# Marks over the limit go from ScalarE to GpSimd, and the first tile's lower half is copied from its score bank

## The chip, the cores and the metric

The kernel runs on one core of a Trainium2 chip. The metric is the device time of one execution in microseconds, the median of several. The core has a TensorE (matrix products, PE in the profile, its weight loads PEld), a VectorE (DVE), a ScalarE (ACT) and a GpSimd (POOL), each with its own instruction stream; semaphores order them. TensorE writes PSUM banks; the others work on SBUF, and VectorE and ScalarE also read the banks.

## What is computed

Eight sequences of 1024 rows and 256 columns go through an attention block and a second attention block without a mask. The first block holds nearly all that matters here: for 16 heads of 64 columns, each row keeps only its 64 largest causal scores.

```python
scores = jnp.einsum('bhqd,bhkd->bhqk', q, k) / np.sqrt(DHEAD)
scores = jnp.where(causal_mask[None, None], NEG_INF, scores)
topk_vals, _ = jax.lax.top_k(scores, TOP_K)          # TOP_K = 64
threshold = topk_vals[..., -1:]
scores = jnp.where(scores < threshold, NEG_INF, scores)
weights = jax.nn.softmax(scores, axis=-1)
out = jnp.einsum('bhqk,bhkd->bhqd', weights, v)
```

The second block is an attention of 16 small heads with the scores transposed, two normalisations and a gelu. The change doesn't touch it.

## The kernel before

The eight batches run in a loop, each on its own. In a batch the 16 heads j follow one another, and a head's 1024 rows are eight tiles of 128 rows; tile i has (i + 1) x 128 columns, since the scores are causal. Tile 0 is called first tile (`FIRST` = 1 is the number of the next), and its rows 64 to 127 are the only ones of it that lose scores. Tiles 1 to 7 find their threshold, the 64th largest score, by guessing.

How a threshold is found. From the mean and variance of a sample VectorE makes a first guess (L1042), ScalarE counts how many scores lie over it by Sign with an accumulator (`count`, L697), VectorE corrects (second guess, L1066), ScalarE counts again, VectorE corrects once more (third guess, L1080), and this last guess is the limit. Then the scores over the limit are taken out into a copy of the tile called `rest`, and VectorE reads the 16 largest of what is left (`take_window`, L1111: a MAX8, a MATCH_REPLACE8, a MAX8 per tile). ScalarE's third count tells which of the 16 is the 64th (`choose`, L1122). Rows for which none fits are counted over TensorE (`flags`), and if there is one, VectorE searches that tile by hand (`search_again`, L1162). Then `probabilities` (L1188) drops the exponentials under the threshold, a SCALAR_TENSOR_TENSOR with two SBUF inputs per tile.

Who takes the scores over the limit out. Tile 1: GpSimd, by a mark (`mark_first`, L883: over the limit gives -3e38, else 0) and an add. Tiles 2 to 7: ScalarE computes Relu(2^27 x (score - limit)) into `rest` (`lift_over`, L714), and GpSimd subtracts that from the scores (`take_off`, L890). The factor needs `lift`, 2^27 times the guess (L1105), beside `limit` (L1107), and since the subtraction leaves no usable number where the threshold is not positive, `choose` also requires a positive threshold (L1143, L1145).

The first tile is sorted in full: `first_tiles` (L1002) takes eight rounds of MAX8 over `firsts`, in which the lower halves of the first tiles of two heads lie one above the other, so it runs once per two heads. `set_aside` (L995) copies the lower half there, from SBUF.

The order of the work around the change is written out by hand, per engine. VectorE, from L1228, for iteration j: variances of head j, window of tile 1 of head j - 1, first guess of j, windows 2 to 4, rotations of queries or keys (`rotate`), second guess, windows 5 to 7, choose for j - 1, third guess of j, output of an earlier head group (`add_out`, L1207, every fourth head), flags, output of head j - 2 (`take_out`), and then alternately a tile's probabilities for j - 1, the taking of a tile's scores from PSUM for j + 1 (`take_scores`, L985) and its sample's statistics. Ahead of the last two tiles' scores lies `first_tiles` for even j, `set_aside` alone for odd j. ScalarE: square root for the spread, first count, evictions of the turned probabilities of j - 2, second count, exponentials of j - 1, `lift_over` of j, third count. GpSimd: adds of the rotations, then marks and subtracts of head j. TensorE: flags, scores of j + 1 through two score banks (each is freed by VectorE's taking), turning the probabilities, early projections, products with the values, now and then the output projection.

Of the kernel before, what the change touches and what calls it, by code (L numbers as in the profile page):

```python
# [56 lines left out]
LIFT = 2.0 ** 27  # L57
# [76 lines left out]
def build(nc, x_d, w1_d, wo1_d, wqk2_d, wv2_d, wo2_d, wff_d, trig_d, ident_d, mask_d, search_d, out_d):  # L134
    with ExitStack() as ctx:
        def sb(name, shape, dt=F32):
            return ctx.enter_context(nc.sbuf_tensor(name, shape, dt))
# [47 lines left out]
        limit = sb("limit", [P, 2])  # L185
        lift = sb("lift", [P, 2, ST])
# [30 lines left out]
        LIFTED = slice(FIRST + 1, ST)  # L217
# [56 lines left out]
        mark_ready = sem("mark_ready")  # L274
        limit_ready = sem("limit_ready")
        lift_ready = sem("lift_ready")
# [389 lines left out]
        def _(act):  # L666
# [13 lines left out]
            with act.Fori(0, B) as b:  # L680
# [33 lines left out]
                def lift_over(j):  # L714
                    act.wait_ge(lift_ready, per_head(b, j) + 1)
                    act.wait_ge(topz_done, b * (HEADS * LATER) + (j * LATER + TOPZ0))
                    for i in range(FIRST + 1, ST):
                        nc.scalar.activation(tile(rest, i), xs(j, i), ACT.Relu, bias=lift[:, j % 2, i:i + 1],  # L718
                                             scale=LIFT).then_inc(over_ready, 1)


# [22 lines left out]
                for j in range(HEADS + 2):  # L744
# [16 lines left out]
                    if j < HEADS:  # L761
                        lift_over(j)
                        count(j, 2)
# [75 lines left out]
        def _(pool):  # L839
# [5 lines left out]
            with pool.Fori(0, B) as b:  # L845
# [37 lines left out]
                def mark_first(j):  # L883
                    nc.gpsimd.tensor_scalar(tile(rest, FIRST), xs(j, FIRST), limit[:, j % 2:j % 2 + 1], REMOVED,  # L884
                                            ALU.is_gt, ALU.mult).then_inc(mark_ready, 1)
                    pool.wait_ge(mark_ready, per_head(b, j) + 1)
                    nc.gpsimd.tensor_tensor(tile(rest, FIRST), tile(rest, FIRST), xs(j, FIRST),
                                            ALU.add).then_inc(z_done, 1)

                def take_off(j, some):  # L890
                    for i in some:
                        n = j * (LATER - 1) + i - FIRST - 1
                        pool.wait_ge(over_ready, b * (HEADS * (LATER - 1)) + (n + 1))
                        nc.gpsimd.tensor_tensor(tile(rest, i), xs(j, i), tile(rest, i),  # L894
                                                ALU.subtract).then_inc(z_done, 1)

                add_ropes(R_USES[:4], acc_copied)
                for j in range(HEADS):
# [7 lines left out]
                    mark_first(j)  # L906
                    take_off(j, range(FIRST + 1, ST))
# [492 lines left out]
```

## Time and profile before

| | before |
|---|---|
| median of 3 runs | 9952.11 us (9942.56 to 9954.87) |
| the profiled execution | 9962.16 us, its span 9960.4 us |
| mean granted TensorE clock | 0.786 |
| VectorE busy | 76% of the span |
| TensorE, ScalarE busy | 64%, 61% |
| GpSimd busy | 23% |

Most of each batch is its 16 heads. Busy time is an average over both blocks; what a change in the heads is worth is read from the heads' own stretches. Where an instruction waits for a port, its time in the profile includes that wait. Lines are those of the kernel above.

### The profile page before, as it was taken

The page shows a single profiled execution, that of the slowest core. Times are in us where ns is not written, and L with a number is a line of the kernel's source. Part 1 is how long each engine was busy: PE and PEld are TensorE (multiplying, and loading weights), DVE is VectorE, ACT ScalarE, POOL GpSimd, SP SyncE. Part 2 cuts the span into 40 slices and gives each one's busy share as a digit, 9 for nine tenths or more (in the row PEclk, how much of TensorE's full clock was granted, in tenths as well). Part 3 has the DMA queues.
Part 4 walks back from the last instruction along what each step waited for, and adds up shares of the span by engine and source line. Part 5 has one row for each costly group of instructions (what it writes and reads, how often), then busy time and mean ns, then how long its engine had stood idle before and what let it go on. Part 6 is the DMA issues. An engine that isn't in the chain of part 4 may idle for free. (4 is left out here: it accounts for less than half of the span.)

```text
span 9960.4 us, 118118 instructions
## 1 busy us (share of the span) xinstructions
PE 6379.5 (64%) x30080; PEld 3879.7 (39%) x30080; DVE 7548.3 (76%) x17492; ACT 6028.8 (61%) x11888; POOL 2246.9 (23%) x1615
## 2 busy tenths in 40 slices
PE   5665766566666575566756657566675666666666
PEld 3444244341444423344234442344423444144441
DVE  7886678766788667788758887588776887678876
ACT  4665666556566565556646666465665665656656
POOL 2331033210223102222022320232202331032310
PEclk7787878678778787777877779777787787877778
DMA  0001100001000110000100001000010000100001
GB/s 24 5 5 41 43 4 9 2 36 48 4 5 5 42 41 4 5 5 2 68 17 5 5 2 68 17 5 5 2 68 17 5 6 26 55 6 5 5 20 54
DMA packets 99505, 198.41 MB, mean 20 GB/s; under 512 B 7552, under 2 KB 24320, under 8 KB 98560
## 3 DMA queue, kind: packets, MB, share of 16 engines
q1 hardware_dynamic: 98688, 189.50, 5.4%
q8 instruction: 270, 4.42, 0.2%
q14 instruction: 547, 4.48, 0.1%
HBM read 113.98 MB, written 75.50 MB: 19 GB/s over the span
## 5 line engine op out<-in xcount | busy, mean ns | idle before, releaser
L703 ACT ACTIVATE sign<-big,guess 128x256 bf16<-128x256 f32 (+6 forms) x2688 | 2188.7, 820 | 237.7 <-DVE guess L1052 224.2
L483 PE MATMUL banks<-kT,qT 128*128 128x512 f32 (+3 forms) x3072 | 1527.8, 630 | 895.8 <-DVE big L990 678.6
L516 PE MATMUL banks<-v,probT 128*128 128x64 f32 x9216 | 1322.5, 298 | 629.4 <-ACT probT L730 629.4
L894 POOL TENSOR_TENSOR big<-big 128x384 f32<-128x384 f32 (+5 forms) x768 | 1544.3, 2045 | 340.2 <-ACT big L718 340.2
L516 PEld LDWEIGHTS banks<-v,probT 128*128 128x128 f32 x9216 | 1294.8, 219 | 699.7 <-ACT probT L730 492.9
L1313 DVE TENSOR_REDUCE nmax<-banks 128x1 f32<-128x1024 f32 x1024 | 1216.1, 1215 | 294.5 <-PE banks L613 287.8
L800 ACT ACTIVATE big<-banks,nmax 128x1024 f32<-128x1024 f32 x1024 | 1128.8, 1114 | 232.6 <-PE banks L626 186.5
L483 PEld LDWEIGHTS banks<-kT,qT 128*128 128x128 f32 x3072 | 629.3, 238 | 1524.0 <-DVE big L990 859.9
L730 ACT ACTIVATE probT<-banks 128x512 f32<-128x512 f32 (+3 forms) x1536 | 687.5, 487 | 774.8 <-PE banks L503 773.7
L1190 DVE SCALAR_TENSOR_TENSOR big<-big,thr 128x128 f32<-128x128 f32 (+7 forms) x1024 | 1087.8, 1069 | 84.3 <-ACT big L710 45.0
L443 PE MATMUL banks<-xnT,w 128*128 128x512 f32 x1536 | 823.7, 698 | 422.9 <-DVE big L990 415.4
L747 ACT ACTIVATE spread<-mean_var 128x7 f32<-128x7 f32 x128 | 26.8, 210 | 1709.5 <-DVEq L1039 1709.5
L613 PE MATMUL banks<-big 128*128 128x512 bf16 x2048 | 652.5, 409 | 456.0 <-ACT big L800 236.9
L990 DVE TENSOR_SCALAR_CACHE_REDUCE big<-banks 128x128 f32<-128x128 f32 (+7 forms) x1024 | 768.3, 750 | 120.5 <-PE banks L486 115.5
L503 PE MATMUL banks<-ident,big 128*128 128x128 f32 x4608 | 813.0, 318 | 71.5 <-DVE big L1190 71.5
L884 POOL TENSOR_SCALAR big<-big,limit 128x256 f32<-128x256 f32 x128 | 146.5, 1144 | 2933.2 <-DVE limit L1107 2933.2
L1115 DVE MAX8 window<-big 128x8 f32<-128x256 f32 (+6 forms) x896 | 731.8, 817 | 69.5 <-DVE mean_var L1036 39.1
L1119 DVE MAX8 window<-big 128x8 f32<-128x256 f32 (+6 forms) x896 | 741.9, 828 | 30.9
L1117 DVE MATCH_REPLACE8 big<-window,big 128x256 f32<-128x256 f32 (+6 forms) x896 | 724.9, 809 | 0.0
L503 PEld LDWEIGHTS banks<-ident,big 128*128 128x128 f32 x4608 | 666.1, 179 | 115.0 <-DVE big L1190 90.1
L710 ACT ACTIVATE big<-big,nbias 128x128 f32<-128x128 f32 (+7 forms) x1024 | 696.4, 764 | 1.4
L718 ACT ACTIVATE big<-big,lift 128x384 f32<-128x384 f32 (+5 forms) x768 | 606.6, 871 | 118.1 <-DVE lift L1105 118.1
(128 smaller groups left out, 8138.3 us busy)
## 6 DMA issues: line engine op xcount, KB each, us to landing
q_stack<-big SPq DMA_DIRECT2D x128, 256.0 KB, 2.6
k_stack<-big SPq DMA_DIRECT2D x128, 256.0 KB, 3.0
big<-q_stack SPq DMA_DIRECT2D x128, 256.0 KB
big<-k_stack SPq DMA_DIRECT2D x128, 256.0 KB
w<-in_w SPq DMA_DIRECT2D x32, 832.0 KB, 4.5
x_in<-in_x SPq DMA_DIRECT2D x8, 1024.0 KB, 7.7
wo<-in_wo SPq DMA_DIRECT2D x32, 256.0 KB, 2.7
out<-acc SPq DMA_DIRECT2D x8, 1024.0 KB, 5.4
```

The lines of the kernel that those rows point to most:

```text
L443: last = nc.tensor.matmul(score[s_slot(*use)][:, m * HALF:(m + 1) * HALF], w1[:, c, w:w + P], xnT[:, c, n * HALF:(n + 1) * HALF], start=(c ...
L483: nc.tensor.matmul(score[s_slot(*use)][:, a:e], qT[:, h // 2, i * P:(i + 1) * P], kT[:, h % 2, a:e], start=True, stop=(e < n))
L503: last = nc.tensor.transpose(turn[t_slot(*use)][:, (m % 4) * P:(m % 4 + 1) * P], tile(expo, i)[:, m * P:(m + 1) * P], ident[:, :])
L516: last = nc.tensor.matmul(pv[j % 2][:, i * DH:(i + 1) * DH], probT[:, i % 2, m, :], v1[:, j // GH % 2, m, :], start=(m == 0), stop=(m == i))
L703: nc.scalar.activation(sign[:, n % 2, 0:(i + 1) * P], xs(j, i), ACT.Sign, bias=guess[:, j % 2, m, i:i + 1], accum_out=signs[:, j % 2, m, i ...
L800: nc.scalar.activation(exp2[:, t % EXPS, :], score2[t % RING2][:, :], ACT.Exp, bias=nmax2[:, t:t + 1], accum_out=sum2[:, t:t + 1]).then_in ...
L894: nc.gpsimd.tensor_tensor(tile(rest, i), xs(j, i), tile(rest, i), ALU.subtract).then_inc(z_done, 1)
L990: nc.vector.tensor_scalar(xs(j, i), score[s_slot(*use)][:, 0:(i + 1) * P], 1.0, None, ALU.mult, ALU.max, accum_out=rowmax[:, j % 2, i:i + ...
L1115: nc.vector.max(window[:, i - FIRST, 0:8], r).then_inc(vec_step, 1)
L1119: nc.vector.max(window[:, i - FIRST, 8:16], r).then_inc(topz_done, 1)
L1190: nc.vector.scalar_tensor_tensor(out=tile(expo, i), in0=xs(j, i), scalar=thr[:, j % 2, i:i + 1], in1=tile(expo, i), op0=ALU.is_ge, op1=ALU ...
L1313: nc.vector.tensor_reduce(nmax2[:, t:t + 1], score2[t % RING2][:, :], AX.X, ALU.max, negate=True).then_inc(nmax2_ready, 1)
```

## The change

All marks go to GpSimd: `take_off` now does for each of tiles 1 to 7 what `mark_first` did for tile 1, a mark and an add, and `lift_over`, `lift`, and the test for a positive threshold go. The reduction that gives the thresholds stays in `choose`, but behind the one that makes the flags. The copy of the first tile's lower half moves: VectorE reads it from the score bank right behind the instruction that takes tile 0's scores, and it is the copy that frees the bank.

```diff
-                def lift_over(j):
-                    act.wait_ge(lift_ready, per_head(b, j) + 1)
-                    act.wait_ge(topz_done, b * (HEADS * LATER) + (j * LATER + TOPZ0))
-                    for i in range(FIRST + 1, ST):
-                        nc.scalar.activation(tile(rest, i), xs(j, i), ACT.Relu, bias=lift[:, j % 2, i:i + 1],
-                                             scale=LIFT).then_inc(over_ready, 1)
...
                     if j < HEADS:
-                        lift_over(j)
                         count(j, 2)
...
-                def mark_first(j):
...
                 def take_off(j, some):
                     for i in some:
-                        n = j * (LATER - 1) + i - FIRST - 1
-                        pool.wait_ge(over_ready, b * (HEADS * (LATER - 1)) + (n + 1))
-                        nc.gpsimd.tensor_tensor(tile(rest, i), xs(j, i), tile(rest, i),
-                                                ALU.subtract).then_inc(z_done, 1)
+                        n = j * LATER + i - FIRST
+                        nc.gpsimd.tensor_scalar(tile(rest, i), xs(j, i), limit[:, j % 2, i:i + 1], REMOVED,
+                                                ALU.is_gt, ALU.mult).then_inc(over_ready, 1)
+                        pool.wait_ge(over_ready, b * (HEADS * LATER) + (n + 1))
+                        nc.gpsimd.tensor_tensor(tile(rest, i), tile(rest, i), xs(j, i),
+                                                ALU.add).then_inc(z_done, 1)
...
-                    nc.vector.tensor_scalar(xs(j, i), score[s_slot(*use)][:, 0:(i + 1) * P], 1.0, None, ALU.mult,
-                                            ALU.max, accum_out=rowmax[:, j % 2, i:i + 1]).then_inc(
-                                                freed[s_slot(*use)], 1)
-
-
-                def set_aside(j):
-                    taken(j, 0)
-                    nc.vector.tensor_copy(firsts[j % 2 * TOPK:(j % 2 + 1) * TOPK, :],
-                                          xs(j, 0)[TOPK:P, :]).then_inc(vec_step, 1)
-                    return step()
+                    op = nc.vector.tensor_scalar(xs(j, i), score[s_slot(*use)][:, 0:(i + 1) * P], 1.0, None, ALU.mult,
+                                                 ALU.max, accum_out=rowmax[:, j % 2, i:i + 1])
+                    if i > 0:
+                        op.then_inc(freed[s_slot(*use)], 1)
+                    else:
+                        nc.vector.tensor_copy(firsts[j % 2 * TOPK:(j % 2 + 1) * TOPK, :],
+                                              score[s_slot(*use)][TOPK:P, 0:P]).then_inc(freed[s_slot(*use)], 1)
...
                     dve.wait_ge(guess_ready, b * (HEADS * COUNTS) + (j * COUNTS + COUNTS))
-                    nc.vector.tensor_scalar(lift[:, p, LIFTED], guess[:, p, 2, LIFTED], LIFT, None,
-                                            ALU.mult).then_inc(lift_ready, 1)
-                    nc.vector.tensor_scalar(limit[:, p:p + 1], guess[:, p, 2, LT][:, 0:1], -1.0, None,
+                    nc.vector.tensor_scalar(limit[:, p, LT], guess[:, p, 2, LT], -1.0, None,
                                             ALU.mult).then_inc(limit_ready, 1)
...
                     nc.vector.tensor_reduce(picks[:, LT], pick[:, :, :], AX.X, ALU.add).then_inc(vec_step, 1)
-                    step()
-                    dve.wait_ge(vec_step, at)
-                    nc.vector.tensor_reduce(thr[:, p, LT], picked[:, :, :], AX.X, ALU.add).then_inc(vec_step, 1)
-                    dve.wait_ge(vec_step, step())
-                    nc.vector.scalar_tensor_tensor(out=picks[:, LIFTED], in0=thr[:, p, LIFTED], scalar=0.0,
-                                                   in1=picks[:, LIFTED], op0=ALU.is_gt,
-                                                   op1=ALU.mult).then_inc(vec_step, 1)
...
                     nc.vector.tensor_reduce(good[:, 0:1], good[:, LT], AX.X, ALU.add).then_inc(good_ready, 1)
-                    return steps[0]
+                    nc.vector.tensor_reduce(thr[:, p, LT], picked[:, :, :], AX.X, ALU.add).then_inc(vec_step, 1)
+                    return step()
...
-                                if i == ST - 1 and j % 2 == 1:
-                                    set_aside(j + 1)
```

## Rows read from the trace of the kernel before

**Rows 1.** The page, busy us, share of the span and instructions of each engine.

```profile
PE 6379.5 (64%) x30080; PEld 3879.7 (39%) x30080; DVE 7548.3 (76%) x17492; ACT 6028.8 (61%) x11888; POOL 2246.9 (23%) x1615
```

**Rows 2.** Windows: steps 2, 3; us, busy PE, PEld, DVE, ACT, POOL, clock, DMA.

```profile
2640.40:2692.80 52.40, 33.51 (x158) 21.16 (x158) 49.02 (x134) 37.03 (x75) 19.99 (x12) 0.83 0.00 1
2692.80:2745.60 52.80, 39.40 (x174) 32.19 (x174) 41.13 (x107) 33.99 (x70) 15.30 (x8) 0.66 0.00 1
```

**Rows 3.** Waits of VectorE: us in total, times, longest us.

```profile
DVE acc L1216 <- PE banks L547: 308.1, 64, 7.8
DVE excess L1060 <- ACT sign L703: 303.3, 58, 9.4
...
DVE big L990 <- PE banks L486: 115.5, 255, 2.4
...
DVE window L1115 <- POOL big L887: 14.8, 8, 1.9
```

**Rows 4.** The page, costliest groups: busy, mean ns, idle before.

```profile
L718 ACT ACTIVATE big<-big,lift 128x384 f32<-128x384 f32 (+5 forms) x768 | 606.6, 871 | 118.1 <-DVE lift L1105 118.1
```

**Rows 5.** Groups by shape, GpSimd, 2554 to 2570, first head of a batch.

```profile
L894 POOL TENSOR_TENSOR big<-big 128x1024 f32<-128x1024 f32 x1 | 2.3, 2347 | 0.0
...
L884 POOL TENSOR_SCALAR big<-big,limit 128x256 f32<-128x256 f32 x1 | 1.1, 1148 | 21.3 <-DVE limit L1107 21.3
...
L887 POOL TENSOR_TENSOR big<-big 128x256 f32<-128x256 f32 x1 | 0.7, 727 | 0.1
```

**Rows 6.** Timelines of VectorE: limits and last tiles' windows; start, us.

```profile
2729.15 1.21 DVE L1115 MAX8 window<-big 128x8 f32<-128x1024 f32 x1
...
8367.72 0.15 DVE L1107 TENSOR_SCALAR limit<-guess 128x1 f32<-128x1 f32 x1
...
8390.15 1.21 DVE L1115 MAX8 window<-big 128x8 f32<-128x1024 f32 x1
...
2554.47 0.15 DVE L1107 TENSOR_SCALAR limit<-guess 128x1 f32<-128x1 f32 x1
...
2580.41 1.21 DVE L1115 MAX8 window<-big 128x8 f32<-128x1024 f32 x1
```

**Rows 7.** Timeline of step 3, VectorE and GpSimd.

```profile
2693.09 1.14 POOL L884 TENSOR_SCALAR big<-big,limit 128x256 f32<-128x256 f32 x1 [11.55 <-DVE limit L1107]
2693.68 0.34 DVE L1190 SCALAR_TENSOR_TENSOR big<-big,thr 128x128 f32<-128x128 f32 x1
...
2694.31 0.73 POOL L887 TENSOR_TENSOR big<-big 128x256 f32<-128x256 f32 x1
2694.71 0.61 DVE L1190 SCALAR_TENSOR_TENSOR big<-big,thr 128x256 f32<-128x256 f32 x1 [0.67 <-ACT big L710]
...
2703.39 6.22 POOL L894 TENSOR_TENSOR big<-big 128x896 f32<-128x896 f32 x2
...
2707.45 2.24 DVE L997 COPY firsts<-big 64x128 f32<-64x128 f32 x1
```

**Rows 8.** Windows, L1190 alone: undisturbed, then steps 1, 2, 3, 10.

```profile
8398.00:8405.00 7.00, 6.08 (x16) 0.51 0.01 4
2587.60:2640.40 52.80, 10.99 (x16) 0.76 0.00 1
2640.40:2692.80 52.40, 8.22 (x16) 0.83 0.00 1
2692.80:2745.60 52.80, 9.04 (x16) 0.66 0.00 1
3088.10:3151.50 63.40, 9.48 (x16) 0.82 0.02 5
```

**Rows 9.** Single lines: ns min/median/max, first and last start.

```profile
L997 DVE COPY firsts<-big x128: 222/1981/2248, 56.5 to 9580.6; 64x128 f32<-64x128 f32 x128
...
L1069 DVE TENSOR_SCALAR change<-excess x128: 170/172/1242, 64.6 to 9599.2; 128x7 f32<-128x7 f32 x128
...
L1173 DVE COPY work<-big x14: 360/972/1836, 170.9 to 9330.3; 128x1024 f32<-128x1024 f32 x6, 128x768 f32<-128x768 f32 x2, 128x896 f32<-128x896 f32 x2, 128x640 f32<-128x640 f32 x2
```

More of the change, by code:

```diff
@@ L56 @@
 DAMPED = 0.85
-LIFT = 2.0 ** 27
 WINDOW = 16
@@ L184, in build @@
         found = sb("found", [1, ST], mybir.dt.int32)
-        limit = sb("limit", [P, 2])
-        lift = sb("lift", [P, 2, ST])
+        limit = sb("limit", [P, 2, ST])
         thr = sb("thr", [P, 2, ST])
@@ L216, in build @@
         LT = slice(FIRST, ST)
-        LIFTED = slice(FIRST + 1, ST)
         quantile, inv_density, half_aim, rank0 = [search[:, n * ST:(n + 1) * ST] for n in range(4)]
@@ L273, in build @@
         over_ready = sem("over_ready")
-        mark_ready = sem("mark_ready")
         limit_ready = sem("limit_ready")
-        lift_ready = sem("lift_ready")
         z_done = sem("z_done")
@@ L881, in taken_off @@
                     hold(pool)
-                def mark_first(j):
[L884 to L888, printed above, removed]
                 def take_off(j, some):
                     for i in some:
-                        n = j * (LATER - 1) + i - FIRST - 1
-                        pool.wait_ge(over_ready, b * (HEADS * (LATER - 1)) + (n + 1))
-                        nc.gpsimd.tensor_tensor(tile(rest, i), xs(j, i), tile(rest, i),
-                                                ALU.subtract).then_inc(z_done, 1)
+                        n = j * LATER + i - FIRST
[4 more added lines that the diff above has]
+                                                ALU.add).then_inc(z_done, 1)
                 add_ropes(R_USES[:4], acc_copied)
@@ L905, in _ @@
                     hold(pool)
-                    mark_first(j)
-                    take_off(j, range(FIRST + 1, ST))
+                    take_off(j, range(FIRST, ST))
                 pool.wait_ge(raw_ready, b * (N_RAW + 2) + N_RAW + 2)
@@ L989, in take_scores @@
                     dve.wait_ge(filled, s_use(b, *use) + 1)
-                    nc.vector.tensor_scalar(xs(j, i), score[s_slot(*use)][:, 0:(i + 1) * P], 1.0, None, ALU.mult,
-                                            ALU.max, accum_out=rowmax[:, j % 2, i:i + 1]).then_inc(
-                                                freed[s_slot(*use)], 1)
-                def set_aside(j):
-                    taken(j, 0)
-                    nc.vector.tensor_copy(firsts[j % 2 * TOPK:(j % 2 + 1) * TOPK, :],
-                                          xs(j, 0)[TOPK:P, :]).then_inc(vec_step, 1)
-                    return step()
+                    op = nc.vector.tensor_scalar(xs(j, i), score[s_slot(*use)][:, 0:(i + 1) * P], 1.0, None, ALU.mult,
[5 more added lines that the diff above has]
+                                              score[s_slot(*use)][TOPK:P, 0:P]).then_inc(freed[s_slot(*use)], 1)
                 def first_tiles(j):
                     w = work[:, 0:P]
-                    dve.wait_ge(vec_step, set_aside(j + 1))
+                    taken(j + 1, 0)
+                    hold(dve)
                     nc.vector.max(top8[:, 0, :], firsts[:, :]).then_inc(vec_step, 1)
@@ L1225, in _ @@
                         take_moments(0, i - 1)
-                set_aside(0)
                 take_moments(0, ST - 1)
```

## The prediction

> **What bounds the kernel now.** I read the engine totals first: VectorE is the busiest, 7548 of 9960 us, GpSimd the idlest, 2247 [rows 1]. Then the stages. I call the time from one limit (end of L1107 of head j, T0) to the next step j. Step 2 takes 52.4 us, with VectorE busy for 49.0: even steps also carry the first tiles. Step 3 takes 52.8 with 41.1 busy, at a granted clock of 0.66 against 0.83 [rows 2]. So VectorE sets the pace of the even steps. In the odd ones it waits, and the list of waits says for what: 303 us in 58 waits of L1060 for ScalarE's counts; besides, 308 us of L1216 for TensorE's output products, 115 us of L990 for scores, and only 15 us for GpSimd, 8 times 1.9 us, once per batch [rows 3]. That last line matters most: GpSimd is almost never late today, with six marks of seven made on ScalarE.
>
> The count that L1060 waits for follows, on ScalarE, the evictions of the turned probabilities, and these follow TensorE and the first guess; all of it starts from the probabilities, scores and variances that VectorE does right after T0. Time gained there counts in both kinds of step. Time gained later (second guess, choose) counts only where L1060 doesn't wait.
>
> **What ScalarE gives up.** 768 Relus, 607 us [rows 4], 4.7 us per head. They lie between the exponentials and the third count, whose result is wanted only by choose, a whole windows stage later. I price this at nothing; it is felt only in the first head of a batch, below.
>
> **What GpSimd takes on.** Today: one mark of 256 columns, 1148 ns, and seven adds or subtracts, from 727 ns (256 columns) to 2347 ns (1024) where nobody disturbs them, five sizes between [rows 5]. They fit 0.19 us + 2.11 ns per column. Marks of 384 to 1024 columns are nowhere in the trace. With the add's fixed 0.19 us the one mark gives 3.74 ns per column; with no fixed part 4.48; with the add's slope, 2.11 ns over 0.6 us. Seven marks (4480 columns) then cost 18.1, 20.1 or 13.7 us. I take 18.1, since fixed parts of one engine should be alike. With adds of 10.8 us in all, 0.08 us from each mark to its add (2694.23 to 2694.31 [rows 7]) and 0.3 us at the start, the tiles are ready at T0 + 2.2, 4.9, 8.4, 12.6, 17.5, 23.2 and 29.7 us (bounds of the last 25.3 and 31.7).
>
> **Where that is late.** In step 3, of the shortest kind, the last tile's first window instruction starts at 2729.15, the limit ended at 2692.8: T0 + 36.3 [rows 2, 6]. So it is hidden in ordinary steps, with some 5 us to spare; if the cover were gone, each us late would cost a us. It is gone twice per batch. Behind the last head's limit there are no scores left to take: limit at 8367.87, last window at 8390.15, T0 + 22.3 [rows 6]. The chain, held up about 1 us by the probabilities, has that tile at 30.7: 8.4 us late, less 0.3 for the shorter choose, and all behind it is serial (flags, probabilities, values, output): +8.1. The first head has no probabilities ahead of its windows: limit at 2554.62, last window at 2580.41, T0 + 25.8 [rows 6]. ScalarE's freed 4.7 us bring the next head's spread forward, but then tiles five, six and seven are waited for; the last starts at 29.7, +3.6 after choose. Eight batches: 8 x 11.7 = 94 us lost (10 to 125 with the bounds of the marks).
>
> **The port.** The mark L884 ran from 2693.09 to 2694.23, and the 128x128 probability L1190 inside it took 0.34 us; the add L887, 2694.31 to 2695.04, held the next L1190, issued at 2694.71, until its end: 0.61 us. The copy L997 took 2.24 us, until the subtracts ended at 2709.61 [rows 7]. So an add on GpSimd shuts out a two-input instruction and a copy on VectorE; the mark doesn't shut out the two-input one.
>
> What this costs now: a head's probabilities are 6.1 us undisturbed and 11.0, 8.2, 9.0 and 9.5 us in steps 1, 2, 3 and 10 [rows 8]. L997 has 222 ns at best and 1981 in the median [rows 9]. After the change, from T0 + 4 to 14, where the probabilities run, GpSimd no longer adds back to back but spends two thirds of its time in marks. Laying the chain above beside step 3, I find three delays, 0.35, 1.15 and 0.3 us: 1.8 instead of 3.0.
>
> **The copy.** L997 goes; VectorE reads 64x128 from the score bank right behind L990 instead. Nearest rows: L1107, the smallest instruction, 0.15 us [rows 6], L997 undisturbed 0.22, the 128x128 probability 0.34; I take 0.22, bounds 0.15 and 0.34. It frees the bank 0.2 us later, and TensorE's third score tile waits for that. L990 waits 0.9 us per head for scores already [rows 3]; a faster VectorE waits more: I add 0.5.
>
> **Small instructions.** GpSimd stays at work until T0 + 30, so nbias (L1031), L1016 and the guesses now meet adds of 1.8 to 2.3 us. L1069, 170 ns alone and 1242 behind an add of the rotation [rows 9], shows what that is. One meeting in three, half an add each: 0.3 us for one instruction or a group of them. Two small instructions (L1145 with its wait, L1105) go, 0.28 us by L1107's 0.15 each, in the eight steps per batch in which L1060 doesn't wait.
>
> **Sum.** Odd steps 3 to 13: copy -2.0 + 0.2, probabilities -1.2, bank and scores +0.7, nbias +0.3 (later ones lie ahead of L1060's wait): -2.0 each. Step 1, whose copy meets nothing: probabilities -3.1, copy 0, +0.7, +0.3: -2.0 too (I round down). Steps 2, 4, 8, 12: copy -1.8 + 0.2, probabilities -0.4 (scores counted in), three small groups +1.0: -1.0. Steps 6, 10, 14 wait for L1216 first and meet the chain's later, longer half: 9.5 to 8.3, -1.2. Per batch 7 x 2 + 4 x 1 + 3 x 1.2 + 8 x 0.28 = 23.8, in eight 191 us. 14 searches by hand (L1173 [rows 9]) already push the stretch beyond GpSimd's work; those steps lose their 1.8: 25 us. Gain 166, loss 94: -72 us. The profiled execution took 9962 us, 2 beyond its span and 10 above the median: 9962 - 72 - 10 = 9880. Own range, with half to 1.3 times the gain and the bounds of the loss: 9785 to 9985.
>
> **Rivals.** (A) Slower: the mark does hold the port against VectorE's copies and plain scalar instructions; no row shows such a meeting. Place: L1016 and L1031, which in steps 2, 4, 8 and 12 fall into the marks of 896 and 1024 columns (3.5 and 4.0 us). Half a mark each, and an add slipping in between the two L1016, make 4 us per step; 0.7 in the odd ones. 8 x (4 x 4 + 7 x 0.7) = 167 us: 10,045. It decides from 72 us on. For it: L997 waited to the subtract's very end. Against: the mark left L1190 alone. The Trainium skill ("SBUF — State Buffer", Who interferes with whom) says that a VectorE instruction in a two-port mode, which copies and scalar instructions can enter, contends with GpSimd, and that the second to come blocks for the whole instruction. By that rule A holds; the trace agrees for subtracts (the copy's 2.24 us), and no run here shows a copy against a mark.
> (B) Slower: TensorE and ScalarE swallow what VectorE gains in odd steps. Then only the even steps' 8 x (4 + 3.6) = 61 us stand against 94, and the small meetings in odd steps cost 8 x 7 x 0.5: 10,010. For it: the 58 waits of L1060. Against: their chain begins with VectorE's variances.
> (C) The marks have a large fixed part, 13.7 us for seven or less. Then the last head loses 4 and the first gains as much; 94 us go: 9790.
> (D) The marks shut out two-input instructions as well. Each of eight probabilities then waits half an instruction of 1 to 4 us unless GpSimd is the one to wait: some 5 us in 112 steps, 10,440. The same section of the Trainium skill says that two SBUF inputs contend with any GpSimd instruction that reads SBUF. By that rule D holds; the 0.34 us inside a mark speak against it.
>
> **Chances.** Forecast 0.45 (0.33 faster, 0.09 same, 0.03 slower), A 0.25, B 0.15 (0.02 same), C 0.12, D 0.03. A measurement of this kernel tells 0.2%, 20 us, from no change. Faster 0.33 + 0.12 = 0.45; same 0.11; slower 0.03 + 0.25 + 0.13 + 0.03 = 0.44. The range goes from the forecast's and C's lower side to A with 25 us of room, 9785 to 10,070, and leaves out D, half of C and the edges.
>
> **What would show it.** Right: marks of 1024 columns at 4.0 us; L1115 waiting for GpSimd some 4 times in each first head and 4 in each last, nowhere else; the new copy near 0.2 us in every head; L1190 under 1000 us in all; L1031 and L1016 never above 2.5 us (A: up to 4); odd steps 2 us shorter at the same granted clock. Wrong: L1115 waiting in ordinary steps, L1016 or L1031 at microseconds in the median, odd steps of unchanged length.

## The result, and the profile after

| | before | after |
|---|---|---|
| median of 6 runs each | 9951.91 us (9940.75 to 9963.58) | 9885.31 us (9869.12 to 9924.78) |
| ratio | | 0.9942, 95% interval 0.9922 to 0.9961 |
| the profiled execution | 9962.16 us, span 9960.4 | 9924.78 us, span 9923.0 |
| mean granted clock | 0.786 | 0.783 |

The change is 67 us faster by the medians, 37 by the profiled executions (this one of the kernel after is the slowest of its six). Forecast was 9880. The sum came out; several of its terms did not. The two halves of the change turned out to pull against each other: the copy gains 244 us, the marks lose 70 alone and 181 on top of the copy. That the sum agrees is in good part luck, as the last part of the account shows.

The page of the kernel after: engine totals, then the groups of marks, adds and probabilities (busy us, mean ns, idle before). They answer to [rows 1, 5].

```profile
PE 6408.4 (65%) x30080; PEld 3923.7 (40%) x30080; DVE 7488.9 (75%) x17236; ACT 5430.2 (55%) x11120; POOL 4237.9 (43%) x2383
...
L872 POOL TENSOR_SCALAR big<-big,limit 128x256 f32<-128x256 f32 (+6 forms) x896 | 2356.6, 2630 | 2174.2 <-DVE limit L1083 2174.2
...
L875 POOL TENSOR_TENSOR big<-big 128x256 f32<-128x256 f32 (+6 forms) x896 | 1439.7, 1607 | 74.7
...
L1160 DVE SCALAR_TENSOR_TENSOR big<-big,thr 128x128 f32<-128x128 f32 (+7 forms) x1024 | 1005.1, 988 | 94.4 <-ACT big L705 47.5
```

ScalarE is 599 us freer and GpSimd's busy time has nearly doubled, both off the bound as foreseen. Marks take 2356.6 / 128 = 18.4 us per head, waits for the port included. VectorE, the busiest engine, loses only 59 us.

Groups by shape on GpSimd in the first head of the third batch:

```profile
L872 POOL TENSOR_SCALAR big<-big,limit 128x1024 f32<-128x1024 f32 x1 | 3.7, 3693 | 0.0
...
L872 POOL TENSOR_SCALAR big<-big,limit 128x512 f32<-128x512 f32 x1 | 2.0, 1995 | 0.0
```

Between these two, 512 columns cost 1698 ns: 3.32 ns per column, with some 0.3 us of fixed part. The forecast had 3.74 and 0.19.

Windows of the kernel after: steps 2 and 3 of the third batch, then the same two of the fourth. Columns as in [rows 2], to which they answer.

```profile
2659.30:2714.70 55.40, 39.97 (x158) 27.73 (x158) 48.35 (x131) 28.90 (x63) 34.94 (x18) 0.74 0.00 1
2714.70:2766.50 51.80, 35.85 (x174) 29.00 (x174) 41.89 (x105) 31.45 (x68) 29.96 (x14) 0.70 0.00 1
3899.90:3951.20 51.30, 35.84 (x158) 22.97 (x158) 48.35 (x131) 30.36 (x66) 34.95 (x18) 0.80 0.00 1
3951.20:3998.20 47.00, 30.27 (x174) 23.46 (x174) 41.86 (x105) 31.23 (x68) 29.96 (x14) 0.79 0.00 1
```

The same step, with the same instructions and VectorE busy for the same time, comes in two lengths, 55.4 or 51.3, 51.8 or 47.0. The granted clock goes with it. Step 2 of the third batch is even longer than before (52.4), since this step is now of the long kind; in the kernel before no step 2 was.

Waits of VectorE after (us in total, times, longest), the rows that answer to [rows 3]:

```profile
DVE acc L1186 <- PE banks L542: 309.3, 64, 8.0
...
DVE excess L1038 <- ACT sign L698: 259.3, 85, 9.4
...
DVE window L1091 <- POOL big L875: 123.9, 65, 2.7
...
DVE big L970 <- PE banks L481: 97.2, 220, 2.4
```

The wait for the counts is shorter in all but falls in 85 places instead of 58; the wait for GpSimd has grown from 14.8 us to 123.9. Where these lie, the timelines of VectorE tell. Limit and last tile's window, first the last head of the third batch, then its first head; they answer to [rows 6].

```profile
3387.03 0.17 DVE L1083 TENSOR_SCALAR limit<-guess 128x7 f32<-128x7 f32 x1
...
3417.98 1.23 DVE L1091 MAX8 window<-big 128x8 f32<-128x1024 f32 x1 [2.70 <-POOL big L875]
...
2576.59 0.17 DVE L1083 TENSOR_SCALAR limit<-guess 128x7 f32<-128x7 f32 x1
...
2605.35 1.23 DVE L1091 MAX8 window<-big 128x8 f32<-128x1024 f32 x1 [2.71 <-POOL big L875]
```

From the limit's end, that is T0 + 30.8 in the last head (22.3 before, 30.7 forecast) and T0 + 28.6 in the first (25.8 before, 29.7 forecast).

Port meetings in the same step 3 as in [rows 7], VectorE and GpSimd together:

```profile
2716.94 1.74 POOL L872 TENSOR_SCALAR big<-big,limit 128x384 f32<-128x384 f32 x1
2717.48 0.29 DVE L975 COPY firsts<-banks 64x128 f32<-64x128 f32 x1
...
2732.22 1.80 POOL L875 TENSOR_TENSOR big<-big 128x768 f32<-128x768 f32 x1
2732.50 1.55 DVE L1009 TENSOR_SCALAR nbias<-rowmax 128x8 f32<-128x8 f32 x1
```

The copy from the bank doesn't notice the mark. The small scalar instruction nbias, 0.15 us of work, stands still until the add of 768 columns ends. In step 1 of the same batch nbias falls into a mark instead, and there it is not held up; further on, the second guess meets an add and the rotations:

```profile
2627.07 2.85 POOL L872 TENSOR_SCALAR big<-big,limit 128x768 f32<-128x768 f32 x1
2628.67 0.15 DVE L1009 TENSOR_SCALAR nbias<-rowmax 128x8 f32<-128x8 f32 x1
...
2640.99 2.35 POOL L875 TENSOR_TENSOR big<-big 128x1024 f32<-128x1024 f32 x1
2641.32 2.05 DVE L1038 SCALAR_TENSOR_TENSOR excess<-signs,search 128x7 f32<-128x7 f32 x1
2643.30 2.49 POOL L858 TENSOR_TENSOR qT<-rope 128x512 f32<-128x512 f32 x2
2643.40 1.20 DVE L1047 TENSOR_SCALAR change<-excess 128x7 f32<-128x7 f32 x1
2644.63 1.19 DVE L1050 TENSOR_TENSOR change<-change,slope 128x7 f32<-128x7 f32 x1
```

Single lines after (ns min/median/max), to [rows 9]:

```profile
L975 DVE COPY firsts<-banks x128: 292/294/295, 44.5 to 9515.9; 64x128 f32<-64x128 f32 x128
L1009 DVE TENSOR_SCALAR nbias<-rowmax x128: 150/164/1558, 56.8 to 9537.5; 128x8 f32<-128x8 f32 x128
L1050 DVE TENSOR_TENSOR change<-change,slope x128: 166/1184/2244, 64.9 to 9547.0; 128x7 f32<-128x7 f32 x128
```

A ledger of VectorE's busy time in single lines over the whole span:

| what, line before and after | before, us | after, us | difference |
|---|---|---|---|
| copy, L997, L975 | 162.7 | 37.6 | -125 |
| probabilities, L1190, L1160 | 1095.4 | 1012.7 | -83 |
| nbias, L1031, L1009 | 19.7 | 86.7 | +67 |
| change by the slope, L1072, L1050 | 46.8 | 111.7 | +65 |
| excess, L1060, L1038 | 58.3 | 74.6 | +16 |
| first guess, L1045 and L1052, L1023 and L1030 | 50.6 | 71.8 | +21 |

The large instructions win 208 us, the small ones lose 169. Not all of either lies on the path that sets the time.

### The profile page after: what moved, and what is told of

Read it like the earlier page. It is cut to its first block and busy times, and to the rows that moved or that the text cites. A ratio compares the mean times of both kernels' runs of the same rounds, so it can differ in the third digit from the quotient of the medians.

```text
span 9923.0 us, 117798 instructions
## 1 busy us (share of the span) xinstructions
PE 6408.4 (65%) x30080; PEld 3923.7 (40%) x30080; DVE 7488.9 (75%) x17236; ACT 5430.2 (55%) x11120; POOL 4237.9 (43%) x2383
## 5 line engine op out<-in xcount | busy, mean ns | idle before, releaser
L872 POOL TENSOR_SCALAR big<-big,limit 128x256 f32<-128x256 f32 (+6 forms) x896 | 2356.6, 2630 | 2174.2 <-DVE limit L1083 2174.2
L478 PE MATMUL banks<-kT,qT 128*128 128x512 f32 (+3 forms) x3072 | 1502.8, 620 | 904.9 <-DVE firsts L975 550.9
L511 PE MATMUL banks<-v,probT 128*128 128x64 f32 x9216 | 1380.8, 307 | 705.2 <-ACT probT L717 705.2
L511 PEld LDWEIGHTS banks<-v,probT 128*128 128x128 f32 x9216 | 1359.5, 229 | 774.5 <-ACT probT L717 529.1
L875 POOL TENSOR_TENSOR big<-big 128x256 f32<-128x256 f32 (+6 forms) x896 | 1439.7, 1607 | 74.7
L1160 DVE SCALAR_TENSOR_TENSOR big<-big,thr 128x128 f32<-128x128 f32 (+7 forms) x1024 | 1005.1, 988 | 94.4 <-ACT big L705 47.5
L895 POOL TENSOR_TENSOR vscaled<-big,rinv 128x64 f32<-128x64 f32 x256 | 74.8, 292 | 2092.7 <-DVE rinv L1275 2092.7
L498 PE MATMUL banks<-ident,big 128*128 128x128 f32 x4608 | 863.6, 332 | 68.6 <-DVE big L1160 68.6
L1091 DVE MAX8 window<-big 128x8 f32<-128x256 f32 (+6 forms) x896 | 732.8, 818 | 174.7 <-POOL big L875 123.9
L498 PEld LDWEIGHTS banks<-ident,big 128*128 128x128 f32 x4608 | 711.5, 189 | 112.1 <-DVE big L1160 83.9
```

Of the source, the lines that this page charges most:

```text
L478: nc.tensor.matmul(score[s_slot(*use)][:, a:e], qT[:, h // 2, i * P:(i + 1) * P], kT[:, h % 2, a:e], start=True, stop=(e < n))
L498: last = nc.tensor.transpose(turn[t_slot(*use)][:, (m % 4) * P:(m % 4 + 1) * P], tile(expo, i)[:, m * P:(m + 1) * P], ident[:, :])
L511: last = nc.tensor.matmul(pv[j % 2][:, i * DH:(i + 1) * DH], probT[:, i % 2, m, :], v1[:, j // GH % 2, m, :], start=(m == 0), stop=(m == i))
L872: nc.gpsimd.tensor_scalar(tile(rest, i), xs(j, i), limit[:, j % 2, i:i + 1], REMOVED, ALU.is_gt, ALU.mult).then_inc(over_ready, 1)
L875: nc.gpsimd.tensor_tensor(tile(rest, i), tile(rest, i), xs(j, i), ALU.add).then_inc(z_done, 1)
L1160: nc.vector.scalar_tensor_tensor(out=tile(expo, i), in0=xs(j, i), scalar=thr[:, j % 2, i:i + 1], in1=tile(expo, i), op0=ALU.is_ge, op1=ALU ...
```

## The experiments

The kernel before, run beside each group, took 9948.31, 9950.21 and 9955.06 us on the three chips used (9951.91 above), so that medians may be laid side by side to some 10 us.

Theory when they were made: the copy out of the bank is the gain, the marks on GpSimd are a loss, at the ends of a batch and in small instructions that now meet adds. Rivals: the marks pay too, by the probabilities' relief, or the loss lies in the marks holding VectorE everywhere.

**Marks alone.** The change with the copy left in SBUF, at its old place behind the scores.

```diff
-                    else:
-                        nc.vector.tensor_copy(firsts[j % 2 * TOPK:(j % 2 + 1) * TOPK, :],
-                                              score[s_slot(*use)][TOPK:P, 0:P]).then_inc(freed[s_slot(*use)], 1)
+                def set_aside(j):
+                    taken(j, 0)
+                    nc.vector.tensor_copy(firsts[j % 2 * TOPK:(j % 2 + 1) * TOPK, :],
+                                          xs(j, 0)[TOPK:P, :]).then_inc(vec_step, 1)
```

> The marks move to GpSimd as in the change, but the first tile's lower half is still copied from SBUF ahead of the last two tiles' scores. Theory 1 (the copy brings the gain; the relief of the probabilities is eaten by VectorE's small instructions that now meet adds, and the two ends of a batch cost some 88 us): slower than before, 9975 to 10010 us, the copy's mean still over 0.8 us. Theory 2 (the alternation of marks and adds is the gain, the copy only a part of it): faster than before or equal, 9900 to 9950 us.

**Copy alone.** The kernel before, with only the copy from the score bank.

```diff
-                    dve.wait_ge(vec_step, set_aside(j + 1))
+                    taken(j + 1, 0)
+                    hold(dve)
...
+                    else:
+                        nc.vector.tensor_copy(firsts[j % 2 * TOPK:(j % 2 + 1) * TOPK, :],
+                                              score[s_slot(*use)][TOPK:P, 0:P]).then_inc(freed[s_slot(*use)], 1)
```

> The kernel before with the copy alone moved to the score bank; marks stay on ScalarE. Theory 1: 128 x (1.27 - 0.29) us go from VectorE, most of it on the path: 9825 to 9865 us, so faster than the whole change (9885). Theory 2: the copy's wait only moves on to the next probabilities and scores, 9900 to 9930 us, slower than the whole change.

Against the kernel before on the same chip (9948.31): marks alone 10018.05 us, ratio 1.007 (1.0056 to 1.0085); copy alone 9704.23, ratio 0.9757 (0.9741 to 0.9773). So the copy is worth 244 us and the marks cost 70, or 181 when they come on top of the copy. The copy alone came out 121 us below its expected range, the marks alone 8 us above theirs. The copy's 125 us in the ledger explain half of its worth. The other half is in steps that shrink by more than the copy: VectorE's wait for the counts falls from 303.3 to 216.1 us. Windows of steps 2 and 3, copy alone:

```profile
2610.90:2661.10 50.20, 34.65 (x158) 21.50 (x158) 47.43 (x134) 36.96 (x75) 20.01 (x12) 0.81 0.00 1
2661.10:2706.60 45.50, 30.38 (x174) 23.28 (x174) 39.11 (x106) 34.08 (x71) 15.30 (x8) 0.80 0.00 1
```

Step 3 has gone from 52.8 us at clock 0.66 [rows 2] to 45.5 at 0.80, so from the long kind to the short. To see how often this happens I sorted the ordinary steps (1 to 13 of all eight batches, without 6 and 10, in which heads are put out, and without those with a search) and counted those over 2.5 us longer than the shortest of their number, "long" below: 20 of 78 before, 17 after, 16 with the marks alone, 5 with the copy alone. In each of these 58 steps the granted clock is 0.50, the low level of 1.2 GHz, in the fifth sixth of the step, where TensorE turns most of the probabilities; ScalarE's counts then come later, and VectorE waits for them. Of the short steps of the kernels before, after and with the copy alone none has that. With the marks alone the count hides some: there the steps 3 and 9 are at the low level in every batch, the shortest 51.5 and 51.6 us long, against 47.2 and 47.3 before. For the copy alone the profiles divide the gain so: the shortest lengths of steps 1 to 14 give 8 x 22.0 = 176 us, and the time that the steps without a search took above them fell from 132 to 37 us.

**The ends of a batch.** The change, but the first and the last head's tiles 2 to 7 are lifted on ScalarE as before.

```diff
+BY_LIFT = (0, HEADS - 1)
...
+                        if j in BY_LIFT:
+                            lift_over(j)
                         count(j, 2)
...
+                        if j in BY_LIFT and i > FIRST:
+                            n = BY_LIFT.index(j) * (LATER - 1) + i - FIRST - 1
+                            pool.wait_ge(lifted, b * (len(BY_LIFT) * (LATER - 1)) + (n + 1))
+                            nc.gpsimd.tensor_tensor(tile(rest, i), xs(j, i), tile(rest, i),
+                                                    ALU.subtract).then_inc(z_done, 1)
+                            continue
```

> The change, except that in the first and the last head of a batch tiles 2 to 7 are lifted on ScalarE as before. Both theories: the waits of the windows for GpSimd (124 us in 65 waits after the change) go but for 8 of 1.9 us, the step of the first head returns from 35.5 to 33.0 us, the last window of the last head from T0 + 30.8 to 22.3: 8 x (2.5 + 8.5) = 88 us less, 9790 to 9815 us. Rival (the tail waits for TensorE's values anyway, so that the late windows cost less than they look): 9830 to 9870 us.

9788.51 us, ratio 0.9831 (0.9817 to 0.9845): 97 us less than the change, 88 expected. VectorE's wait for GpSimd is back at 14.8 us in 8 places, step 0 back at 33 us (35.5 in the change), and the stretch from the last head's limit to the first limit of the next batch 10 us shorter in the mean of seven. The ends' price is measured.

**nbias out of the way.** The change, with nbias taken just before the third guess instead of ahead of the variances.

```diff
                 def take_variances(j):
...
-                    nc.vector.tensor_scalar(nbias[:, p, :], rowmax[:, p, :], -SC1, None,
-                                            ALU.mult).then_inc(nbias_ready, 1)
...
+                        take_biases(j)
                         third_guess(j)
```

> The change, with the small scalar instruction that makes the exponentials' biases moved from ahead of the variances to ahead of the third guess, where GpSimd is idle. Theory (small instructions that meet adds on GpSimd take back part of the gain): its mean falls from 0.68 to 0.16 us, and where VectorE sets the pace or the counts wait for it that counts: 30 to 60 us less, 9825 to 9855 us. Rival (odd steps are set by TensorE and ScalarE at the granted clock): no change, 9875 to 9895 us.

9780.14 us, ratio 0.9825 (0.9811 to 0.984): 105 us less than the change, where 30 to 60 were expected. Its own line explains 66 of it (86.7 to 20.8 us). nbias after the move, in ns:

```profile
L1021 DVE TENSOR_SCALAR nbias<-rowmax x128: 159/161/173, 83.6 to 9450.5; 128x8 f32<-128x8 f32 x128
```

It meets nothing there. Two more things came with it: where nbias had met an add, the first guess no longer starts up to 1.4 us late, and of 17 long steps 13 are left.

**Is it the marks that make nbias dear?** The kernel with the copy alone, and the same move of nbias.

> A control for the late nbias: the kernel before with the copy from the bank, and nbias just before the third guess. Without marks on GpSimd nbias met nothing (151 ns in each of 128 heads), so if the 105 us came from its meetings with adds, nothing changes here: 9704, 15 either way. If the late place helps by itself, because the first guess starts one instruction earlier, this one gains as well, up to 100 us: 9600 to 9680.

9769.52 us, ratio 0.9814 (0.9795 to 0.9834), against 9704 without the move. So the move by itself gains nothing, and its gain in the change goes with the marks and adds there. That it costs 65 us here, I had not expected. The shortest step 2 is 1.1 us longer and the shortest step 3 1.9 us, and 14 steps are long instead of 5, four of them step 3. Why the clock falls there stays open.

**Source or place of the copy.** The kernel before, the copy still from SBUF but right behind tile 0's scores.

```diff
+                    if i == 0:
+                        taken(j, 0)
+                        nc.vector.tensor_copy(firsts[j % 2 * TOPK:(j % 2 + 1) * TOPK, :],
+                                              xs(j, 0)[TOPK:P, :]).then_inc(vec_step, 1)
+                        aside[0] = step()
...
-                                if i == ST - 1 and j % 2 == 1:
-                                    set_aside(j + 1)
```

> The kernel before, with the copy still from SBUF but moved right behind tile 0's scores. There GpSimd subtracts back to back, so if the source is what counts the copy waits there too, about 1 us in the mean (subtracts of 384 and 512 columns take 1.0 to 1.3 us), and the probabilities after it are no better off: of the 244 us that the copy from the bank brought a half at most, 9830 to 9950. If the place is what counts, 9704 as with the copy from the bank.

The same edit to the change.

> The changed kernel, but the lower half is copied from SBUF, at the new place right behind tile 0's scores, instead of from the score bank. If the source is what counts, the copy meets GpSimd's adds there: about 0.25 us where a mark runs or nothing, up to 1.5 us where an add does, 0.6 us in the mean, and the kernel is 128 x 0.35 = 45 us slower than the change or more, 9930 to 9980. If the place is what counts (not at the end of the scores behind the long adds, but early), the copy stays under 0.35 us in the mean and the time is the change's, 9885. If a copy waits for marks as well, its longest is above 1.5 us with a mark running.

On the kernel before: 9749.29 us, ratio 0.9792 (0.9773 to 0.9811), 201 us gained against 244 from the bank. On the change: 9765.41, ratio 0.9819 (0.9805 to 0.9833), 120 us better than from the bank. Both lie outside what was expected. In the kernel before, the early place brings 201 of the 244 us with either source. But the source is not nothing: at the same early place SBUF is 45 us worse than the bank in the one kernel and 120 better in the other. First the copy in the kernel before with the early copy, then in the change with it:

```profile
L995 DVE COPY firsts<-big x128: 222/224/2045, 41.5 to 9392.3; 64x128 f32<-64x128 f32 x128
```

```profile
L975 DVE COPY firsts<-big x128: 222/270/1808, 44.1 to 9379.2; 64x128 f32<-64x128 f32 x128
```

From SBUF it is 0.07 us shorter than from the bank where nobody disturbs it, and it begins inside a subtract or add in few heads, 29 of 128 in the one and 6 in the other; at the old place the median was 1981 ns [rows 9]. Inside marks of 384 columns it took 0.27 us, 78 times. My expectation that it would wait for subtracts about 1 us in the mean at the early place too was wrong: the mean is 0.55. Where it does begin inside an add, the source decides: from SBUF it took 1.49 us or more inside adds of 768 columns, from the bank 0.29. In the change with the early copy the probabilities' line is 72 us shorter than in the change and 11 steps are long instead of 17; what of its 120 us comes from which is not shown.

What separates the copy from the bank from the early copy from SBUF, in the kernel before, is mostly one step. Windows of step 1, copy from the bank: the whole step, then the stretches before and while TensorE turns most of the probabilities.

```profile
2564.60:2610.90 46.30, 34.04 (x158) 22.44 (x158) 43.46 (x108) 30.34 (x65) 17.31 (x10) 0.83 0.00 1
2587.80:2595.50 7.70, 3.99 (x21) 2.93 (x19) 7.53 (x13) 6.04 (x16) 1.16 (x1) 0.88 0.00 0
2595.50:2603.20 7.70, 7.70 (x66) 7.70 (x66) 7.31 (x12) 3.69 (x9) 1.39 (x2) 0.90 0.00 0
```

The same three with the early copy from SBUF:

```profile
2584.60:2638.50 53.90, 41.24 (x158) 28.65 (x158) 44.88 (x107) 31.05 (x66) 16.47 (x10) 0.72 0.00 1
2611.50:2620.50 9.00, 6.24 (x31) 6.24 (x31) 8.65 (x14) 4.76 (x12) 2.56 (x2) 0.60 0.01 2
2620.50:2629.50 9.00, 9.00 (x45) 9.00 (x45) 8.79 (x15) 2.29 (x5) 0.00 (x0) 0.50 0.00 0
```

VectorE is busy for 1.4 us more: in this step the copy from SBUF begins inside a subtract of 384 columns and takes 0.69 us instead of 0.29, and the probability behind it 1.53 instead of 0.83. The step is 7.6 us longer: TensorE gets through 45 instructions in 9 us at the low level (1.2 GHz) instead of 66 in 7.7 us mostly at the high one (2.4 GHz). It is so in all eight batches. The shortest lengths of the steps 2 to 14 lie within 0.4 us of each other in the two kernels. 8 x 7.6 = 61 us, and besides 10 steps are long instead of 5; the kernels lie 45 us apart by their medians, 88 by the profiles. That the clock makes the step long fits these rows; no run held the clock fixed, so this is not shown apart from what else moves.

**Do times add up here?** The change, the lower half copied from the bank a second time into a tile that nobody reads.

```diff
+                                              score[s_slot(*use)][TOPK:P, 0:P]).then_inc(vec_step, 1)
+                        step()
+                        nc.vector.tensor_copy(again[:, :],
                                               score[s_slot(*use)][TOPK:P, 0:P]).then_inc(freed[s_slot(*use)], 1)
```

> The change, and the lower half copied from the bank a second time into a tile that nobody reads. If times add up, this costs 0.29 us in each of 128 heads: 9885 + 37 = 9922. If the place in time at which things meet GpSimd and at which TensorE's clock falls decides more than the instruction itself, the result is off that sum by over 40 us, either way: under 9880 or over 9960, with another number of long steps among the steps 2 and 3.

9970.7 us, ratio 1.0019 (0.9999 to 1.0039): 85 us for 37 us of work. nbias, 0.3 us later:

```profile
L1013 DVE TENSOR_SCALAR nbias<-rowmax x128: 154/1143/1559, 52.1 to 9562.3; 128x8 f32<-128x8 f32 x128
```

Its sum is 117.6 us instead of 86.7: the 22 that passed inside marks of 768 columns now meet the add behind them. The line that multiplies the change by the slope (L1050, here L1054) went from 111.7 to 138.5 in the same way. The probabilities rose by 24 us, while L1038 and the first guess fell by 46. The profiles lie only 21 us apart, as the one here is the fastest of its six and the one of the change the slowest, so the lines can't be laid against the 85 us one by one. They do show that an instruction costs here, beside its own time, what it moves into or out of GpSimd's adds.

**All mends together.** The change with the ends lifted and nbias late; then also with the early copy from SBUF; and the copy alone once more, for comparison on the second one's chip.

> Both mends at once: the changed kernel with the first and the last head of a batch lifted on ScalarE, and with nbias taken just before the third guess. If the ends (97 us) and nbias (105 us) are separate costs they add: 9885 - 202 = 9683, and even the copy alone (9704) is reached although GpSimd makes the marks of 14 heads of 16. If both mends mostly buy the same thing, the clock of the same odd steps, they overlap: 9730 to 9780. NBias stays near 160 ns in all heads, waits for GpSimd's tiles are gone.

> The change with all that helped it: the ends lifted on ScalarE, nbias late, and the lower half copied from SBUF right behind tile 0's scores. If the 120 us by which that source beat the bank are a cost of their own (the bank is free 0.3 us earlier), they add: 9710 - 120 = 9590. If they were other meetings of nbias and of the probabilities with GpSimd and fewer steps at the low clock, which the two mends have already removed, nothing is added: 9690 to 9730.

> The kernel before with the copy from the bank alone, once more, to stand beside the change with all mends on one chip: 9704, 15 either way. If the mended change is faster than this by over 20 us, marks on GpSimd are worth having; if it is slower or the same, the copy is all there is to have.

Ends and nbias: 9709.91 us, ratio 0.9769 (0.9754 to 0.9785). With the early copy: 9716.94, ratio 0.9767 (0.9748 to 0.9785). Copy alone: 9716.5, ratio 0.9762 (0.9746 to 0.9779). The two mends add up nearly in full (175 of 202 us). The early copy's 120 us do not come on top of them; with it alone 11 steps were long, with the two mends 11, with all three 15. Against the copy alone, the 672 marks that GpSimd then makes beyond the 128 it always made bring nothing and cost nothing that can be told. But the kernel of the control, with the copy and the same late nbias and the Relus on ScalarE, took 9769.52 us: against that one they bring 60. So what the marks are worth by themselves hangs on where nbias lies, and these runs don't settle it. The copy alone beats the kernel before and the change, with the smallest edit.

## Why the prediction was right in sum, step by step

**ScalarE freed: nothing.** Not contradicted, but not shown apart either. ScalarE is 599 us less busy, and with both costs mended the kernel is where the copy alone is, though 60 us below the copy with the late nbias.

**The marks' time and the ends.** 18.1 us per head were forecast for marks that nothing disturbs, 18.4 measured with their waits. The shortest of each size make 16.9, with 3.7 us for 1024 columns instead of 4.0 and a larger fixed part, and 1.5 us pass in waiting: two errors that cancel. The loss at the ends, 94 us, was measured at 97 by taking it away, and rival C, in which it is nothing, falls. Of it the last head gave +8.5 us per batch (forecast 8.1) and the first +2.5 (forecast 3.6).

**The port.** That an add on GpSimd shuts out a two-input instruction and a copy on VectorE, and a mark not the two-input one, held with few exceptions (below). Rival A, that a mark holds up copies and scalar instructions, falls: nbias took 0.15 us in each of the 22 marks of 768 columns that it met, and L1016 (now L994) 147 to 151 ns everywhere, 56 times inside a mark. The Trainium skill ("SBUF — State Buffer", Who interferes with whom) says that copies and scalar instructions can enter a two-port mode, which blocks against GpSimd for a whole instruction; the adds agree (1.55 us for nbias), the marks in those 22 places don't. Rival D falls with the probabilities, whose sum went down, 1095.4 to 1012.7 us. The lines named as signs agreed in part: L1160 has 1005 us where under 1000 was asked for, L1031 (now L1009) never exceeds 1.56, and the 65 waits for GpSimd all lie in first and last heads, five in each first and three or four in each last. But odd steps at the same clock were to be 2 us shorter, and some were not (below).

**The copy.** 0.22 us were taken, 0.29 measured, in marks, adds and idle alike. This is one of the two terms that failed. By its own working it was worth 1.8 us in six odd steps and 1.6 in four even ones, 8 x (6 x 1.8 + 4 x 1.6) = 138 us, or 98 less the 0.7 for bank and scores in seven odd steps. Its run alone gave 244 us, 1.9 us in each of the 128 heads, although its line shrank by 0.98. The forecast had no term for what an earlier start of the counts does to the long steps.

**Small instructions.** The other term that failed, a loss taken too small as the copy's gain was. "One meeting in three, half an add each", 0.3 us per instruction or group, makes 0.3 us in the odd steps and 1.0 in four even ones, 8 x (7 x 0.3 + 4 x 1.0) = 49 us. The ledger has 169, though not all of it on the path. A meeting is no lottery here: with an order written out by hand nbias meets one of two adds in 56 of 128 heads, that of 768 columns in 28 and that of 896 in 28, and waits for most of it, 1.0 to 1.4 us. And L1038, L1047 and L1050 each meet the next add in turn, as the rows of step 1 show: 2.05, 1.20 and 1.19 us one behind the other.

**The steps.** Both odd steps that the forecast worked with, 1 and 3 of the third batch [rows 2, 8], were of the long kind, 52.8 us each where the shortest of their numbers took 47.1 and 47.2; and 159 of the 303 us that VectorE waited for counts [rows 3] lay in the 20 long steps. So over half of the waiting that it took for the odd steps' own went with the low level of the clock. Shortest length of each step number before and after, against -2.0 for the odd ones: steps 3, 7, 11 and 13 -2.3 to -3.2; steps 1, 5 and 9 only -0.1 to -0.4. In step 1 the probabilities fell by more than the 3.1 us of the forecast, from 10.99 us [rows 8] to

```profile
2612.20:2659.30 47.10, 6.92 (x16) 0.79 0.00 1
```

(windows of the probabilities alone, step 1 of the kernel after). These 4.1 us were lost again in the same step: 2.7 in the three instructions just named, which took 0.36, 1.21 and 0.17 us in that step before, and 1.4 in the first guess (L1023 and L1030, 0.79 and 0.94 instead of 0.15 and 0.17). This one step 1 still fell from 52.8 to 47.1, being no longer long; in the five batches in which it was short before, it stayed at 47.1.

That is what rival B would have looked like, but not by its mechanism: GpSimd took the gain, not TensorE. In steps 1, 5 and 9 GpSimd goes from its last add straight into the rotations' adds, and L1050, the multiplication by the slope, ends with the second of these, at T0 + 33.3 to 33.6, whether L1038 began at T0 + 28.9 or at 30.8. It ends there with nbias out of the way too, and the shortest of these steps stay at 46.9 us. With the copy alone that multiplication ends at T0 + 31.3 to 32.5. The forecast had found GpSimd's chain covered by some 5 us in ordinary steps; that held for the windows, which wait for its results, and not for small instructions, which wait until its adds end. It had also put the later ones at nothing in odd steps, "ahead of L1060's wait".

Even steps 2, 4, 8 and 12: -0.8 to -1.0, forecast -1.0. Steps 6 and 10: -2.4 and -2.7, step 14 -0.7, forecast -1.2 each. In sum 20.9 us per batch, 167 in eight, where 191 less 25 for searches stood. That this agrees to 1 us is luck: the copy's gain and the small instructions' loss were both taken too small by some 100 us, and the two cancel.

**Where 167 less 88 and the 37 us between the profiles part.** 8 x (8.5 + 2.5) = 88 us of loss leave 79. The steps 1 to 14 took 15 us more above their shortest lengths than before, and those with a search by hand 20 more. That leaves 44, and 7 are not traced. The forecast had set its odd steps "at the same granted clock" and not asked how many would be at which. Its own range, 9785 to 9985, was narrower than its bounds of gain and loss taken together, which give 9746 to 9994; the result lies inside both.

## What to carry to other kernels

Ask of every instruction on the path which GpSimd instruction will run beside it after the change, by its place in a fixed order, and not by an average: in this kernel a 0.15 us instruction waited 1.4 us in the same place head after head. A chain that is covered as far as others wait for its results is not covered where they wait for its adds to end. When a change has two halves, price and run each alone; here one half was worth 244 us, the other cost 181 on top of it, and the whole looked like a small success. Where a step comes in two lengths at two levels of the clock, count the steps of each length in the profile before, since here 1.4 us of work ahead of them went with 7.6 us of step.

## What the runs showed of the hardware that was not expected

- A mark in progress let nearly everything of VectorE pass: of the 5,400 instructions of the kernel after that begin inside one, 96 took over 0.15 us longer than the shortest of their shape, and 77 of these began within 0.8 us of the mark's start, as L1030 in step 1, 0.08 us after it. In the change with the early copy from SBUF there were others at the other end: 28 times nbias began some 0.56 us before the end of a mark of 896 columns and took until that end, 0.51 to 0.60 us instead of 0.15. With 1.25 us still to go it passed at once. What a mark does in its first and last parts was not tried. Timeline of GpSimd and VectorE after, step 1 of the third batch:

```profile
2631.79 3.27 POOL L872 TENSOR_SCALAR big<-big,limit 128x896 f32<-128x896 f32 x1
2631.87 0.94 DVE L1030 SCALAR_TENSOR_TENSOR guess<-mean_var,offset 128x7 f32<-128x7 f32 x1
```

- A mark that is to begin while a probability holds the port waits itself. In step 3 of that batch, same view, the mark of 768 columns took 3.82 us instead of 2.85. So the marks' mean lies above their best time. VectorE can pay for that later: it is the add behind this mark, so put off by a microsecond, that nbias met at 2732.50.

```profile
2727.73 1.70 DVE L1160 SCALAR_TENSOR_TENSOR big<-big,thr 128x1024 f32<-128x1024 f32 x1
...
2728.32 3.82 POOL L872 TENSOR_SCALAR big<-big,limit 128x768 f32<-128x768 f32 x1
```

- A copy of 64 x 1 elements (L994) took 147 to 151 ns in all 128 places, 4 of them inside adds, where an instruction of 128 x 8 elements was held up by over a microsecond.
